# Eight-core Perceiver stack: who multiplies the latent attentions' shares by the inverse sums

## The chip, the cores and the metric

The kernel runs on the 8 cores of one Trainium2 chip, one program on all of them, each core with 8 of the 64 batch rows. The metric is the device time of the slowest core, in microseconds (us). No core waits for another.

## What is computed

Four layers, each a cross attention, a self attention and a feed-forward part, all in float32 on x of 64x32x256. The change lies in the cross attentions of layers 1 and 2, which attend with 16 heads to 257 context rows of width 64:

```
scores = einsum('bhsr,bhlr->bhsl', q_r, k_r)     # 32 rows x 257 keys, each head
attn   = softmax(scores, axis=-1)
ctx_c  = einsum('bhsl,bld->bhsd', attn, kv_r)
out    = einsum('bhsl...->bsm', ...)             # through w_kc_kv and Wo, joined ahead
```

(The last line stands for two more products with weights.) Layer 1 (`L1x`) turns queries and context with rotary tables first; layer 2 (`L2x`) uses the context that is turned already.

## The kernel before

The program has four levels, each a block of its own with semaphores of its own; an all-engine barrier within the core stands between them. Within a level each engine (TensorE, ScalarE, VectorE, GpSimd, SyncE for transfers) has one instruction stream. It is made of the pieces that the functions add with `@block.gpsimd` and the like, in the order in which the functions are called, and runs in that order alone. A `wait_ge` at the head of a stream holds all that comes behind it.

Level 2 holds L1x, L1a (slot attention) and L1f (mixture of experts). Level 3 holds L2x, L2a (the wide self attention) and L2f (a feed-forward part with 4-bit weights).

`latent_attention_block` (line 1784) does either latent attention. A core has 256 rows, two tiles of 128. A tile has 8 units, one for each batch row and half of the heads; a unit is two groups `g` of 128 rows (4 heads by 32 positions) by 257 keys. Over a tile, each engine goes through its own hand-written steps, lagged by units:

- TensorE: scores of unit k (line 1960), transposes of the shares of unit k-2 (line 1970, waits for `shared`), contexts of unit k-3 (line 1980), way out (line 1939) twice a tile.
- VectorE: the negated maximum of each score row of unit k (line 2082), the reciprocal of the sums of unit k-1 (line 2087) and a wait for it, the two multiplications of the shares by it in place (line 2091, 128x256 each), the last key's row added to the context of unit k-3 (line 2095).
- ScalarE: exponentials of unit k with their sums (line 2029), copies of the transposed shares (line 2042).

Score banks are three, `pr` buffers for the shares eight, so that four units can be at hand.

GpSimd's stream around it: in level 2, `contexts.rotate` (line 3229) turns the context rows, then line 2770 of L1a follows. In level 3, the cast of a bias table (line 2363, from `WideBiases`), then `LoraWeights` (line 3262), which waits for all loads of L2f and makes the up weights out of their 4-bit values (lines 2410 and 2412), then the memset of line 2487 in L2a, which waits for the end of L2x, and L2a's rotary sums (line 2493). The down weights' pair of 2410 and 2412 comes later, within L2a. What L2f's first pair makes is used first by line 2440, near the end of L2a.

SyncE issues the loads of level 3 in the order L2a_biases, L2a, L2f (line 3260), some 12 MB, then waits for the end of L2x before it loads L3x and L3a (line 3272).

```python
class LoraWeights:
        @level.block.gpsimd
        def _(pool):
            self.scale(pool, 0)
    def scale(self, pool, n):
        pool.wait_ge(self.W.arrived, self.W.count)
        self.nc.gpsimd.tensor_scalar(q.bitcast(F32), q, -7.5, None, ALU.add).then_inc(self.centred, 1)
        pool.wait_ge(self.centred, n + 1)
        self.nc.gpsimd.tensor_tensor(w, w, q.bitcast(F32), ALU.mult).then_inc(self.scaled, 1)
# in build, lines 3261 to 3263
                biases = WideBiases(nc, env, level, own, 4, H // 4)
                lora = LoraWeights(nc, env, level)
                latent_attention_block(nc, env, level, d, "L2x", False, biases.split)
```

Of the kernel before, what the change touches and what calls it, by code (L numbers as in the profile page):

```python
# [24 lines left out]
ALU = mybir.AluOpType  # L25
# [3 lines left out]
P = 128  # L29
# [5 lines left out]
TILES = BC * S // P  # L35
# [1742 lines left out]
def over_units(tile):  # L1778

    for t in range(TILES + 1):  # L1780
        tile(t, t % 2, t > 0, t < TILES)


def latent_attention_block(nc, env, level, d, tag, rotate, aside=None, contexts=None):
# [5 lines left out]
    with ExitStack() as ctx:  # L1790
# [18 lines left out]
        PR = 8  # L1809
        pr = [L.sb(f"pr{j}", [P, KEYS]) for j in range(PR)]  # L1810
        pT = two("pT", [P, 2, 2, P])
        st = L.sb("st", [P, 3, 16])
# [15 lines left out]
        block = L.open()  # L1828
        if not rotate:
            L.row_scales(env)  # L1830
        UNITS = 8
# [11 lines left out]
        def bank_of_big(h):  # L1843
            return p_s[0][:, :] if h % 2 else p_a[:, :]
# [6 lines left out]
        def bank_of_context(at):  # L1851
            return p_a if at[1] % 2 else p_c

        def unit(s, lane, k, back, here):

            if k >= s:
                return (lane, k - s) if here else None
            return (1 - lane, k - s + UNITS) if back else None

        def batch(k):  # L1860
            return k % BT

        def half(k):
            return k // BT

        def score_bank(lane, g):
            return p_s[(g + lane) % 3]
# [131 lines left out]
        def _(act):  # L1999
# [48 lines left out]
                front(s)  # L2048
            over_units(tile)

        @block.vector
        def _(dve):
            def norm(n):
                nc.vector.tensor_scalar(xn[n][:, :], x[:, n, :], env["mv"][:, n, 0:1], env["rstd"][:, n, :],
                                        ALU.subtract, ALU.mult).then_inc(xn_ready, 1)

            def turn_head(h):
                f, e = h // 2, h % 2
                dve.wait_ge(big_psum, h + 1)
                if f > 1:  # L2060
                    dve.wait_ge(q_psum, f - 1)
                a = bank_of_big(h).rearrange("p (j t n) -> p j t n", j=2, t=TILES)
                out = qr[f % 2][:, :, e, :].rearrange("p j (t n) -> p j t n", t=TILES)
                for t in range(TILES):
                    last = nc.vector.tensor_tensor(out[:, 0:2, t, :], a[:, 0:1, t, :].to_broadcast([P, 2, P]),
                                                   tabQ[:, 0:2, :], ALU.mult)
                last.then_inc(turned, 1)
                nc.vector.tensor_tensor(out[:, 2, :, :], a[:, 1, :, :], tabQ[:, 2:3, :].to_broadcast([P, TILES, P]),
                                        ALU.mult).then_inc(turned, 1)

            def front(s):
                if rotate and 0 < s <= H:
                    turn_head(s - 1)

            def tile(t, lane, back, here):
                for k in range(UNITS if here else END):
                    n = UNITS * t + k
                    if here:
                        for e in range(2):
                            g = 2 * k + e  # L2080
                            dve.wait_ge(scores, 16 * t + g + 1)
                            nc.vector.tensor_reduce(st[:, 0, g:g + 1], score_bank(lane, g)[:, 0:KEYS], AX.X, ALU.max,  # L2082
                                                    negate=True).then_inc(maxed, 1)
                    if at := unit(1, lane, k, back, here):
                        g = 2 * at[1]
                        dve.wait_ge(exped, 2 * n)
                        nc.vector.reciprocal(st[:, 2, g:g + 2], st[:, 1, g:g + 2]).then_inc(inverse, 1)
                        dve.wait_ge(inverse, n)
                        for e in range(2):
                            p = pr[(g + e) % PR][:, 0:2 * P]  # L2090
                            nc.vector.tensor_scalar(p, p, st[:, 2, g + e:g + e + 1], None, ALU.mult).then_inc(shared, 1)  # L2091
                    if at := unit(3, lane, k, back, here):
                        b, u = batch(at[1]), half(at[1])
                        dve.wait_ge(c_psum, n - 2)
                        nc.vector.tensor_scalar(cT[at[0]][:, 4 * u:4 * u + 4, S * b:S * b + S],
                                                bank_of_context(at)[:, 0:P].rearrange("p (a n) -> p a n", a=4),
                                                kvT[at[0]][:, b, KEYS - 1:KEYS], None, ALU.add).then_inc(cT_ready, 1)
                    if k == 4 and back:
                        dve.wait_ge(y_psum, t)
                        nc.vector.tensor_tensor(x[:, t - 1, :], x[:, t - 1, :], p_f[:, 0:D], ALU.add).then_inc(y_added, 1)  # L2100
                        dve.wait_ge(y_added, t)
                        nc.vector.bn_stats(env["stats"][:, t - 1, :], x[:, t - 1, :]).then_inc(x_out, 1)

            if rotate:
                dve.wait_ge(W.arrived, W.count)
            else:
                dve.wait_ge(L.rows_scaled, 1)
                for n in range(TILES):
                    norm(n)
            if aside:  # L2110
                aside(dve)
            for s in range(FRONT):
                front(s)
            over_units(tile)
            dve.wait_ge(x_out, TILES)
            L.done(x_out, TILES)
# [1014 lines left out]
def build(nc, d, out):  # L3131

    with ExitStack() as ctx:
# [87 lines left out]
        with ExitStack() as sems, ExitStack() as own, ExitStack() as moe:  # L3221
            level = Level(nc, sems)
            for name, width in (("wqk", 2 * H * 64), ("ws", H * 64), ("wv", H * P), ("wg", H * P)):
                W["L1a"].room(own, "left", name, [P, DC, width], source=d[f"L1a_{name}"])
            W["L1a"].room(own, "left", "gn", [P, 1], source=d["L1a_gn"])
            with nc.Block() as level.block:
                contexts.load_turning(level.block, d, latent1)
                loads(level, "L1a")
                contexts.rotate(level)
                latent_attention_block(nc, env, level, d, "L1x", True, contexts=contexts)  # L3230
                latent1.close()
                W["L1a_out"].room(moe, "right", "wo", [P, H, D], source=d["L1a_wo"])
                W["L1f"].room(moe, "right", "wg", [P, DC, 8], source=d["L1f_wg"])
                W["L1f"].room(moe, "right", "w1", [P, DC, 8 * P], source=d["L1f_w1"])
                W["L1f"].room(moe, "right", "w2", [P, 8, D], source=d["L1f_w2"])
                W["L1f"].room(moe, "right", "before", [P, 8, 8], source=d["c_before"])
                loads(level, "L1a_out", "L1f", ready=[level.done])
                slot_attention_block(nc, env, level, d, "L1a")
                moe_block(nc, env, level, d, "L1f")
                bring_root(level)  # L3240
            between_levels(level)
# [250 lines left out]
```

## Time and profile before

| | |
|---|---|
| median of 2 runs | 645.48 us (643.31 and 647.65) |
| the profiled execution | 647.65 us |
| its span on core 7, the slowest | 645.9 us |
| spans of the 8 cores | 612.8 to 645.9 us |
| TensorE busy | 544.8 us, 84% |
| VectorE busy | 353.4 us, 55% |
| ScalarE busy | 206.2 us, 32% |
| GpSimd busy | 145.5 us, 23% |

PE is TensorE's matmuls, PEld its weight loads (they overlap PE), DVE VectorE, ACT ScalarE, POOL GpSimd, SPq the issue of a transfer by SyncE. L2091 is line 2091 of the kernel. A row of a timeline gives the start in us from the beginning of the core's span, the duration in us, the engine, line, operation, what is written and read with the sizes, how many were merged into the row, and in brackets the idle time before with what ended it. Where several are merged, the duration is that of all of them. The clock of TensorE has two levels here, 2.4 GHz (1.00 in a table) and 1.2 GHz (0.5).

### The profile page before, as it was taken

How to read it: one execution, taken by the hardware profiler on the slowest of the kernel's cores; microseconds unless marked ns; L12 is line 12 of the kernel's file. 1: busy time of each engine (PE TensorE's matmuls, PEld its weight loads, DVE VectorE, ACT ScalarE, POOL GpSimd, SP SyncE). 2: the span in 40 equal slices, each digit the busy share in tenths (PEclk: the TensorE clock that was granted, in tenths of full speed). 3: DMA queues.
4: the chain of work that ended last, by engine and by line, in shares of the span. 5: the costliest groups of instructions: out<-in, count | busy, mean ns of one | idle time of the engine just before them, and what ended most of it. 6: DMA issues, size and time to landing. Idle time of an engine off the chain costs nothing. (4 is left out here: it accounts for less than half of the span.)

```text
span 645.9 us, 7983 instructions; the slowest of 8 cores (612.8 to 645.9 us)
## 1 busy us (share of the span) xinstructions
PE 544.8 (84%) x3028; PEld 389.3 (60%) x3028; DVE 353.4 (55%) x753; ACT 206.2 (32%) x502; POOL 145.5 (23%) x105
## 2 busy tenths in 40 slices
PE   3967879899899799899997778994879999984853
PEld 2545657677566655877575356662776867753532
DVE  2747932234468165424543528686588973447446
ACT  3334432422366322330222125561002213132233
POOL 2500020039300010020002000015274586710003
PEclk9988956999989988788867788896789997897767
DMA  8993524397000420000000008970700400000000
GB/s 234 277 311 136 192 92 126 96 291 259 1 1 2 176 88 1 0 1 1 0 1 0 1 5 253 336 229 0 209 1 0 131 2 0 1 0 1 0 1 17
DMA packets 17582, 56.08 MB, mean 87 GB/s; under 512 B 4144, under 2 KB 7888, under 8 KB 15112
## 3 DMA queue, kind: packets, MB, share of 16 engines
q1 hardware_dynamic: 12648, 44.69, 21.8%
q10 hardware_dynamic: 4896, 10.89, 5.4%
q8 instruction: 24, 0.39, 0.3%
q14 instruction: 14, 0.11, 0.1%
HBM read 55.31 MB, written 0.26 MB: 86 GB/s over the span
## 5 line engine op out<-in xcount | busy, mean ns | idle before, releaser
L2650 DVE TENSOR_TENSOR L2a_t<-L2a_p_p,L2a_rope 64x512 f32<-64x512 f32 (+1 forms) x48 | 33.1, 690 | 9.1 <-PE L2a_p_p L2544 7.8
L2778 POOL TENSOR_TENSOR L1a_og<-L1a_og,L1a_row 128x512 f32<-128x512 f32 x8 | 8.1, 1040 | 111.1 <-DVE L1a_row L3073 111.1
L2493 POOL TENSOR_TENSOR L2a_qk<-L2a_t 128x512 f32<-128x512 f32 x16 | 21.3, 1334 | 30.8 <-DVE L2a_t L2650 30.8
L1590 POOL TENSOR_TENSOR L3f_sum<-L3f_act,L3f_powers 128x512 f32<-128x512 bf16 x4 | 5.7, 1435 | 67.3 <-DVE L3f_powers L1672 67.3
L2921 PE MATMUL L1a_p_f<-L1a_out_wo,L1a_oT 128*128 128x256 f32 x64 | 18.5, 454 | 1.8 <-ACT L1a_oT L2977 1.5
L2091 DVE TENSOR_SCALAR L2x_pr<-L2x_pr,L2x_st 128x256 f32<-128x256 f32 x32 | 19.2, 643 | 0.6
L2613 ACT COPY L2a_v<-L2a_p_p 128x512 f32<-128x512 f32 x8 | 4.7, 581 | 45.8 <-PE L2a_p_p L2565 45.8
L2029 ACT ACTIVATE L2x_pr<-L2x_p_s,L2x_st 128x257 f32<-128x257 f32 x32 | 15.0, 474 | 12.3 <-DVE L2x_st L2082 12.2
L2029 ACT ACTIVATE L1x_pr<-L1x_p_s,L1x_st 128x257 f32<-128x257 f32 x32 | 14.9, 473 | 11.8 <-DVE L1x_st L2082 11.6
L2544 PE MATMUL L2a_p_p<-L2a_xT,L2a_wq 128*128 128x128 f32 x128 | 18.5, 303 | 0.0
L2544 PEld LDWEIGHTS L2a_p_p<-L2a_xT,L2a_wq 128*128 128x128 f32 x128 | 16.9, 212 | 2.2 <-issue 2.2
L1970 PE MATMUL L2x_p_T<-ident,L2x_pr 128*128 128x128 f32 x64 | 11.9, 311 | 7.3 <-DVE L2x_pr L2091 7.3
L125 ACT ACTIVATE rstd<-row_moments,eps 128x2 f32<-128x2 f32 x12 | 3.5, 296 | 44.0 <-DVE row_moments L120 44.0
L2921 PEld LDWEIGHTS L1a_p_f<-L1a_out_wo,L1a_oT 128*128 128x128 f32 x64 | 14.3, 229 | 5.4 <-issue 2.1
L2082 DVE TENSOR_REDUCE L1x_st<-L1x_p_s 128x1 f32<-128x257 f32 x32 | 12.1, 420 | 9.9 <-PE L1x_p_s L1960 9.5
L2625 ACT ACTIVATE L2a_oT<-L2a_p_p,L2a_bv 128x128 f32<-128x128 f32 x32 | 8.8, 379 | 26.6 <-PE L2a_p_p L2583 26.6
L2790 PE MATMUL L1a_p<-L1a_wg,L1a_xT 128*128 128x512 f32 x32 | 17.3, 703 | 0.0
L2816 PE MATMUL L1a_p<-L1a_xT,L1a_wqk 128*128 128x128 f32 x128 | 16.2, 293 | 1.1 <-ACT L1a_xT L2934 1.1
L2790 PE MATMUL L1a_p<-L1a_wv,L1a_xT 128*128 128x512 f32 x32 | 17.2, 699 | 0.0
L2816 PEld LDWEIGHTS L1a_p<-L1a_xT,L1a_wqk 128*128 128x128 f32 x128 | 15.8, 207 | 1.7 <-ACT L1a_xT L2934 1.7
L3004 DVE SCALAR_TENSOR_TENSOR L1a_abd<-L1a_p,mask 128x512 f32<-128x512 f32 x16 | 11.0, 692 | 10.4 <-PE L1a_p L2838 10.4
L2770 POOL TENSOR_SCALAR L1a_out_wo<-L1a_out_wo,L1a_gn 128x4096 f32<-128x4096 f32 x1 | 3.7, 3682 | 57.5 <-DMA L1a_out_wo<-in_L1a_wo 57.5
(539 smaller groups left out, 1396.4 us busy)
## 6 DMA issues: line engine op xcount, KB each, us to landing
L1xw_slot<-in_L2x_joins ACTq DMA_DIRECT2D x16, 256.0 KB, 2.9
L1xw_slot<-in_L2x_joins ACTq DMA_DIRECT2D x8, 480.0 KB, 3.6
L1x_wq<-in_L1x_wq SPq DMA_DIRECT2D x1, 2048.0 KB, 12.8
L1x_wc<-in_L1x_wc SPq DMA_DIRECT2D x1, 2048.0 KB, 23.2
L1a_wqk<-in_L1a_wqk SPq DMA_DIRECT2D x1, 2048.0 KB, 13.2
L1a_wv<-in_L1a_wv SPq DMA_DIRECT2D x1, 2048.0 KB, 22.8
L1a_wg<-in_L1a_wg SPq DMA_DIRECT2D x1, 2048.0 KB, 25.2
L1a_out_wo<-in_L1a_wo SPq DMA_DIRECT2D x1, 2048.0 KB, 7.7
```

What stands on the lines that cost most here:

```text
L1970: last = nc.tensor.transpose(p_T[at[1] % 2][:, e, c, :], pr[g % PR][:, c * P:(c + 1) * P], ident[:, :])
L2029: nc.scalar.activation(pr[g % PR][:, :], score_bank(lane, g)[:, 0:KEYS], ACT.Exp, bias=st[:, 0, g:g + 1], accum_out=st[:, 1, g:g + 1]).the ...
L2082: nc.vector.tensor_reduce(st[:, 0, g:g + 1], score_bank(lane, g)[:, 0:KEYS], AX.X, ALU.max, negate=True).then_inc(maxed, 1)
L2091: nc.vector.tensor_scalar(p, p, st[:, 2, g + e:g + e + 1], None, ALU.mult).then_inc(shared, 1)
L2493: nc.gpsimd.tensor_tensor(qk[:, f // N, G * (f % N):G * (f % N) + G, :], t1[f % 2][:, :, :], t2[f % 2][:, :, :], ALU.add).then_inc(qk_read ...
L2544: last = nc.tensor.matmul(bank[:, g, :], w[:, k, h * P:(h + 1) * P], xT[:, k, :], start=False, stop=(k == DC - 1 and g == G - 1), skip_gro ...
L2625: last = nc.scalar.activation(oT[:, h, :], p_p[n % 3][:, g, :], ACT.Identity, bias=bv[:, h:h + 1])
L2650: nc.vector.tensor_tensor(out[r, :, :], bank[src, :, :], rope[src, tab:tab + 1, :].to_broadcast([rows, G, P]), ALU.mult).then_inc(swapped, 1)
L2790: last = nc.tensor.matmul(out, xT[:, k, :], weights[:, k, cols], start=(k == 0), stop=(k == DC - 1))
L2816: last = nc.tensor.matmul(bank(QK + f)[:, c * P:(c + 1) * P], wqk[:, k, (4 * f + c) * P:(4 * f + c + 1) * P], xT[:, k, :], start=(k == 0), ...
L2921: last = nc.tensor.matmul(p_f[:, 0:D], oT[:, h, :], wo[:, h, :], start=(h == 0), stop=(h == H - 1))
L3004: nc.vector.scalar_tensor_tensor(dst[:, 4 * n:4 * n + 4, :], bank(i + n)[:, :].rearrange("p (a b) -> p a b", a=4), scale, mask01[:, :].uns ...
```

## The change

In both latent attentions the two multiplications of a unit go from VectorE's stream to a new piece of GpSimd's. The new piece is written inside `latent_attention_block`, so it stands in GpSimd's stream where that function is called. It waits for the reciprocals by the semaphore `inverse`. VectorE's wait for its own reciprocal goes with them. Nothing else is changed; `shared` counts as before.

```diff
@@ -2048,6 +2048,15 @@
                 front(s)
             over_units(tile)
 
+        @block.gpsimd
+        def _(pool):
+            for n in range(TILES * UNITS):
+                pool.wait_ge(inverse, n + 1)
+                for e in range(2):
+                    g = 2 * (n % UNITS) + e
+                    p = pr[g % PR][:, 0:2 * P]
+                    nc.gpsimd.tensor_scalar(p, p, st[:, 2, g:g + 1], None, ALU.mult).then_inc(shared, 1)
+
         @block.vector
         def _(dve):
             def norm(n):
@@ -2085,10 +2094,6 @@
                         g = 2 * at[1]
                         dve.wait_ge(exped, 2 * n)
                         nc.vector.reciprocal(st[:, 2, g:g + 2], st[:, 1, g:g + 2]).then_inc(inverse, 1)
-                        dve.wait_ge(inverse, n)
-                        for e in range(2):
-                            p = pr[(g + e) % PR][:, 0:2 * P]
-                            nc.vector.tensor_scalar(p, p, st[:, 2, g + e:g + e + 1], None, ALU.mult).then_inc(shared, 1)
                     if at := unit(3, lane, k, back, here):
                         b, u = batch(at[1]), half(at[1])
                         dve.wait_ge(c_psum, n - 2)
```

## Rows read from the trace of the kernel before

**Rows 1.** Cores: span of each and its mean granted clock

```profile
core 6: 642.1 us, clock 0.853
core 7: 645.9 us, clock 0.847
```

**Rows 2.** Windows of core 7: busy time by engine in each; columns as headed

```profile
core 7: us, PE busy (x) PEld busy (x) DVE busy (x) ACT busy (x) POOL busy (x), PEclk, DMA share, GB/s
174.00:184.00 10.00, 9.20 (x45) 5.42 (x43) 6.65 (x23) 6.57 (x23) 0.00 (x0) 0.66 0.00 0
184.00:216.90 32.90, 31.41 (x246) 20.74 (x242) 22.43 (x78) 19.58 (x61) 0.00 (x0) 1.00 0.01 1
...
433.70:443.70 10.00, 2.91 (x21) 2.00 (x19) 9.96 (x4) 0.87 (x2) 9.88 (x2) 0.79 0.00 0
443.70:451.30 7.60, 6.00 (x26) 4.27 (x26) 1.94 (x6) 1.87 (x2) 0.00 (x0) 0.60 0.00 0
451.30:530.00 78.70, 71.39 (x431) 57.36 (x432) 63.29 (x79) 10.62 (x27) 46.50 (x27) 0.93 0.24 70
530.00:570.00 40.00, 39.23 (x160) 30.51 (x159) 14.79 (x29) 10.09 (x27) 24.99 (x21) 0.87 0.00 0
```

**Rows 3.** Timeline of GpSimd on core 7, around the end of L2x

```profile
433.72 5.38 POOL L2410 TENSOR_SCALAR L2f_qu<-L2f_qu 128x2048 f32<-128x2048 int32 x1 [43.47 <-DMA L2f_bd<-in_L2f_bd]
439.18 4.50 POOL L2412 TENSOR_TENSOR L2f_su<-L2f_su,L2f_qu 128x2048 f32<-128x2048 f32 x1
451.32 1.80 POOL L2487 MEMSET L2a_pbd<- 128x2048 f32 x1 [7.64 <-DVE stats L2102]
```

**Rows 4.** Timeline of core 7: L2x's first shares, its stall and its end

```profile
400.52 0.62 DVE L2091 TENSOR_SCALAR L2x_pr<-L2x_pr,L2x_st 128x256 f32<-128x256 f32 x2
...
400.93 0.70 PE L1970 MATMUL L2x_p_T<-ident,L2x_pr 128*128 128x128 f32 x4
...
433.88 9.96 DVE L2091 TENSOR_SCALAR L2x_pr<-L2x_pr,L2x_st 128x256 f32<-128x256 f32 x2
...
450.83 0.43 DVE L2102 BATCH_NORM_STATS2 stats<-x_rows 128x6 f32<-128x256 f32 x1
```

**Rows 5.** Timeline of core 7: L1x's first transposes and its last statistics

```profile
176.97 1.11 PE L1970 MATMUL L1x_p_T<-ident,L1x_pr 128*128 128x128 f32 x4
...
216.44 0.43 DVE L2102 BATCH_NORM_STATS2 stats<-x_rows 128x6 f32<-128x256 f32 x1
```

**Rows 6.** Timeline of core 7: a unit of L1x in its steady part

```profile
191.55 0.70 PE L1960 MATMUL L1x_p_s<-kvT,L1x_qT 64*128 64x257 f32 x4
...
192.29 0.76 DVE L2082 TENSOR_REDUCE L1x_st<-L1x_p_s 128x1 f32<-128x257 f32 x2 [1.99 <-PE L1x_p_s L1960]
...
192.96 0.16 DVE L2087 RECIPROCAL L1x_st<-L1x_st 128x2 f32<-128x2 f32 x1
...
193.15 0.62 DVE L2091 TENSOR_SCALAR L1x_pr<-L1x_pr,L1x_st 128x256 f32<-128x256 f32 x2
...
193.36 0.70 PE L1960 MATMUL L1x_p_s<-kvT,L1x_qT 64*128 64x257 f32 x4
...
194.00 0.66 PE L1970 MATMUL L1x_p_T<-ident,L1x_pr 128*128 128x128 f32 x4
```

**Rows 7.** Costliest groups of GpSimd on core 7: busy, mean ns | idle before

```profile
L2770 POOL TENSOR_SCALAR L1a_out_wo<-L1a_out_wo,L1a_gn 128x4096 f32<-128x4096 f32 x1 | 3.7, 3682 | 57.5 <-DMA L1a_out_wo<-in_L1a_wo 57.5
...
L707 POOL TENSOR_TENSOR L0f_g<-L0f_h 128x256 f32<-128x256 f32 x1 | 0.7, 727 | 12.0 <-ACT L0f_h L851 12.0
```

**Rows 8.** Timeline of core 7: how fast GpSimd follows VectorE

```profile
458.89 2.13 DVE L2650 TENSOR_TENSOR L2a_t<-L2a_p_p,L2a_rope 128x512 f32<-128x512 f32 x3 [5.62 <-PE L2a_p_p L2544]
...
461.10 1.27 POOL L2493 TENSOR_TENSOR L2a_qk<-L2a_t 128x512 f32<-128x512 f32 x1 [7.98 <-DVE L2a_t L2650]
```

**Rows 9.** Timeline of GpSimd on core 6, around the end of L2x

```profile
441.42 4.50 POOL L2412 TENSOR_TENSOR L2f_su<-L2f_su,L2f_qu 128x2048 f32<-128x2048 f32 x1
452.63 1.80 POOL L2487 MEMSET L2a_pbd<- 128x2048 f32 x1 [6.72 <-DVE stats L2102]
```

## The prediction

> **What bounds the kernel now.** I read the cores first [rows 1]: core 7 sets the time, 645.9 us of span in an execution of 647.65 us, so 1.75 us lie outside it. The medians shown stand at 645.48 us, 2.2 us under that execution. The sum below is made against 647.65; 2.2 come off at the end. Core 6 is only 3.8 us shorter, so it has to move with core 7 for the forecast to hold.
>
> Next the table of windows of core 7 [rows 2]. In the steady part of the first latent attention (184 to 216.9) TensorE is busy 31.41 of 32.90 us at a granted clock of 1.00 (2.4 GHz), VectorE 22.43, GpSimd nothing. GpSimd is free here, and VectorE isn't the bound; TensorE is. The second latent attention is not the same picture: from 433.7 to 443.7 TensorE does 2.91 us of work in 10 while GpSimd works 9.88.
>
> The timeline of GpSimd [rows 3] says what that is. After 43.47 us of waiting for the last weight of L2f, it subtracts 7.5 from 2048 int32 columns (5.38 us) and multiplies the scales in (4.50 us): 433.72 to 443.68. This pair comes from `LoraWeights`, built in line 3262, ahead of `latent_attention_block(..., "L2x")` in line 3263. An engine runs its pieces in the order in which they are written down. Its next instruction, the memset of line 2487, waits for the end of the second attention. So GpSimd's queue has one gap in the stage where the attention needs it, and a 43 us wait stands at its head.
>
> The rows of the stage itself [rows 4] show the first transposes at 400.93, two multiplications by the inverse sums taking 9.96 us together at 433.88 (beside GpSimd's pair; 0.62 us is usual [rows 6]), to 443.84, and the last statistics at 450.83.
>
> **The change, part by part.**
>
> *Removed:* 64 multiplications of VectorE, two per unit, 0.62 us per unit, and its wait for the reciprocal. 32 units times 0.62 are 19.8 us of VectorE's time. Their worth is read from one unit [rows 6]: the scores start at 191.55 and again at 193.36, a period of 1.81 us, and TensorE's matmuls (scores, transposes at 194.00) show no idle before them. TensorE fills the period, so I count the relief at nothing. If VectorE were paired with TensorE as a bound, a gap ahead of the scores would show; none does.
>
> *Added to GpSimd:* 64 multiplications of 128x256 with one scalar per partition. No row has this shape. The start cost comes from the two-input products: 0.727 us for 256 columns [rows 7], 4.50 us for 2048 [rows 3], so (4.50 - 0.727)/1792 = 2.1 ns a column and 0.727 - 0.54 = 0.19 us for the start. The nearest in kind is the one with a per-partition scalar [rows 7]: (3.68 - 0.19)/4096 = 0.85 ns a column. So m = 0.19 + 0.22 = 0.41 us, which I take as it has the same operands. Lower bound 0.22 us (no start cost); upper bound the two-input product, 0.727 us. The subtraction on int32 columns [rows 3], 5.38 us for 2048, would give 0.19 + 0.65 = 0.84 us; it converts from int32, which nothing here does, so it stays a far bound. Waking costs little: VectorE's three products end at 461.02 and GpSimd starts at 461.10 [rows 8], 0.08 us.
>
> *Does it fit a unit?* Take a unit at rest [rows 6]. The two maxima run 192.29 to 193.05, the reciprocal fills the time to 193.12, and today the shares are done at 193.77; TensorE transposes them from 194.00, those of the second share from about 194.29. On GpSimd the first share is done at 193.20 + m, the second at 193.20 + 2m, and TensorE sees them some 0.09 later. The second binds: 193.29 + 2m must not exceed 194.29, so m may be 0.50 us. At 0.41 nothing is lost. At 0.727 each unit grows by 2 x 0.227 = 0.45 us. The tail of each attention, where nothing else covers the pair, loses some 2 x 0.41 + 0.08 - 0.62 = 0.28 us. The first latent attention therefore moves by 0 to +0.5 us; its GpSimd work ahead (turning the context) is over before the first shares, as line 3229 is written first and the scores wait for it anyway.
>
> The Trainium skill, GPSIMD Engine Reference, section 4.1 (Engine selection), speaks against moves like this one: elementwise work belongs on VectorE, GpSimd is about twice as slow with two inputs, and roughly at line rate with one. By its two-input case the sum would be rival A's, 693 us, by its one-input case mine; the row with a scalar operand [rows 7] is on the one-input side.
>
> *Moved, in the second attention.* The new piece is written after the pair of line 2400 and before line 2487. The first shares of L2x, due at 400.52 now, can start no sooner than 443.68. Behind the waiting instruction on TensorE stand, in order, the scores of unit 3 and all contexts; ScalarE then waits for scores and transposes, VectorE for the scores of unit 3. Only units 0 to 2 have their exponentials. Nothing else of the level can fill in: L2a begins with the rows that L2x writes. So TensorE idles some 43 us. SP's loads of L3x and L3a wait for the end of L2x too; they take a few us and are needed far later, so they cost nothing.
>
> From the first transposes to the last statistics an undisturbed stage takes 176.97 to 216.87, 39.9 us on this core [rows 5]. That template has its own slow start: 174 to 184 ran at a granted clock of 0.66 [rows 2]; I expect the same after the idle time. After the change: 443.68 + 0.08 + 0.41 + 0.09 = 444.26 for the first transposes, + 39.9 = 484.2. Now the stage ends at 450.83 + 0.43 = 451.26. The difference is +32.9 us.
>
> Check by the other way: the first transposes move from 400.93 to 444.26, +43.3; the stall of 433.88 to 443.84 no longer falls within the stage, 0.62 - 9.96 = -9.3; the end (443.7 to 451.3) no longer runs at clock 0.60 [rows 2]: of its 6.00 us of TensorE work, at a mean of 0.60, up to 40% or 2.4 us go. That makes +31.6 to +34.0, which holds +32.9.
>
> The stall of today comes from two engines in each other's way: two multiplications of VectorE, 0.31 us each in its pace [rows 6], took 9.96 us beside GpSimd's pair. By the Trainium skill, SBUF — State Buffer, section Who interferes with whom, the two share a port pair as an exclusive lock, held for a whole instruction; the trace agrees, as both of VectorE's end with GpSimd's. The change takes VectorE's side of it away, which is the -9.3 above, and by no reading more.
>
> *Core 6* [rows 9]: its pair ends at 445.92 and its L2x at 452.6 (where line 2487 starts). 445.92 + 0.58 + 39.9 = 486.4, so +33.8, and its 642.1 becomes 675.9; core 7's 645.9 becomes 678.8. Core 7 stays last.
>
> *Sum:* 647.65 + 32.9 (L2x) + 0 (L1x) = 680.6 us by the profiled execution; less 2.2 to the median, **678 us**.
>
> **Rivals.**
>
> *A, the dear multiplication.* If m is 0.727 us, each of 32 units grows by 0.45: +14.5 us, 693 us (by the far bound of 0.84, 0.68 a unit and 700 us, which I give 0.02 of this chance). For it: that is the only row of this width on GpSimd. Against it: it has two inputs, and the row with a scalar is more than twice as fast a column. Chance 0.12. It decides from m above 0.50 us.
>
> *B, the clock gives back.* A TensorE that has rested 43 us might be granted more afterwards. Now 451.3 to 530 has 0.93 and 530 to 570 has 0.87 [rows 2]. At 1.00 throughout, 78.7 x 0.07 + 40 x 0.13 = 10.7 us come back: 668 us. Against it: the rest of 7.6 to 10 us seen here was followed by 0.60, not by more. Chance 0.09.
>
> *C, not slower: GpSimd's multiplications come ahead of the pair.* Were the shares of L2x ahead of line 2410 in GpSimd's queue, the stage would run undisturbed from 400.93 to 440.8, and the pair, which is needed first by line 2440 near the end of L2a, would follow. The end moves by -10.4 us: 635 us, within or just at 2% faster. It decides solely by the order of the two pieces; lines 3262 and 3263 speak against it. Chance 0.03.
>
> *D, the relief counts.* If VectorE were what paces the units, both stages would gain, but no more than TensorE's idle time in them, 32.90 - 31.41 = 1.5 us each [rows 2]: 675 us, inside my own range, and so part of my forecast's chance.
>
> **How the numbers follow.** My forecast has 0.76, its own range 672 to 686 (the 4 us between the two runs shown, m from 0.22 to 0.6, 3 us of clock). The whole range reaches to B and A: 668 to 693. About 2% is what a measurement here can tell from no change, that is 13 us; my forecast, A and B all lie above +20 us. Slower 0.96, same 0.03, faster 0.01: what is left is C and what I don't see.
>
> **What would show it.** In the profile after: GpSimd's first multiplication of L2x right at the end of its pair (near 443.7 on core 7), and ahead of it some 43 us in which TensorE waits for GpSimd in line 1970; 64 multiplications of about 0.41 us; the first latent attention still about 40 us long, its transposes without idle time; no VectorE instruction of 5 us near the pair; L2x ending near 484, and everything behind it as long as before. I am wrong if the L2x shares start before the pair, if transposes in L1x wait for GpSimd in each unit (then A), or if L2a and the stages behind it shrink (then B).

## The result, and the profile after

| | before | changed |
|---|---|---|
| median | 647.68 us (12 runs, 637.59 to 677.68) | 692.17 us (14 runs, 676.20 to 726.51) |
| ratio | | 1.056, 95% interval 1.048 to 1.064 |
| profiled execution: slowest core | 645.9 us (core 7) | 692.5 us (core 3) |
| VectorE, GpSimd busy | 353.4, 145.5 us | 328.8, 203.6 us |

Some executions run in a slower state, in which half of the cores show a lower granted clock or the time lies over 1.5% above the fastest; the ratio above, and the times, ratios and counts of runs given for the experiments below, leave these out, while the medians of this table take all runs.

Slower, as forecast: 678 us against the 645.48 us shown first is a ratio of 1.050, the measured one 1.056, some 36 us. The measured ratio rests on two runs of the changed kernel (676.20 and 678.71 us). The medians of all runs are 44.5 us apart, and the range of 668 to 693 holds the 692.17 at its upper end. In twelve runs the median of before stands 2.2 us above that of the two shown.

The waits of core 3 in the second latent attention, longest first (who waited, for whom: us in total, times, longest):

```profile
DVE L2x_st L2091 <- PE L2x_p_s L1960: 53.2, 14, 44.7
PEld L2x_p_T L1970 <- POOL L2x_pr L2058: 48.5, 11, 42.9
ACT L2x_pT L2042 <- PE L2x_p_T L1970: 45.7, 3, 43.0
PE L2x_p_T L1970 <- POOL L2x_pr L2058: 45.1, 9, 42.5
POOL L2f_qu L2415 <- DMA L2f_bd<-in_L2f_bd: 42.7, 1, 42.7
```

TensorE, VectorE and ScalarE stand behind one wait, and the last row names its root: GpSimd's first instruction of the pair (line 2410 before, 2415 now) is waiting for the weights of L2f. The timeline where it ends:

```profile
439.10 5.38 POOL L2415 TENSOR_SCALAR L2f_qu<-L2f_qu 128x2048 f32<-128x2048 int32 x1 [42.69 <-DMA L2f_bd<-in_L2f_bd]
444.56 4.49 POOL L2417 TENSOR_TENSOR L2f_su<-L2f_su,L2f_qu 128x2048 f32<-128x2048 f32 x1
449.03 3.62 POOL L2058 TENSOR_SCALAR L2x_pr<-L2x_pr,L2x_st 128x256 f32<-128x256 f32 x4
...
450.01 0.69 PE L1970 MATMUL L2x_p_T<-ident,L2x_pr 128*128 128x128 f32 x2 [42.48 <-POOL L2x_pr L2058]
```

It answers to [rows 3, 4]: the first shares come right behind the pair. The surprise is their length, 3.62 us for four. The costliest groups of GpSimd have it for both attentions (busy, mean ns | idle before):

```profile
L2058 POOL TENSOR_SCALAR L1x_pr<-L1x_pr,L1x_st 128x256 f32<-128x256 f32 x32 | 29.1, 923 | 22.2 <-DVE L1x_st L2096 22.2
L2058 POOL TENSOR_SCALAR L2x_pr<-L2x_pr,L2x_st 128x256 f32<-128x256 f32 x32 | 29.1, 923 | 11.0 <-DVE L2x_st L2096 11.0
```

0.923 us each, where VectorE took 0.35 (median of 32 in line 2091). And TensorE waits for them, as the timeline of L1x on the same core shows against the undisturbed unit of [rows 6]:

```profile
194.16 0.70 PE L1960 MATMUL L1x_p_s<-kvT,L1x_qT 64*128 64x257 f32 x4
194.90 0.76 DVE L2091 TENSOR_REDUCE L1x_st<-L1x_p_s 128x1 f32<-128x257 f32 x2 [2.19 <-PE L1x_p_s L1960]
...
195.57 0.15 DVE L2096 RECIPROCAL L1x_st<-L1x_st 128x2 f32<-128x2 f32 x1
195.82 3.63 POOL L2058 TENSOR_SCALAR L1x_pr<-L1x_pr,L1x_st 128x256 f32<-128x256 f32 x4 [2.21 <-DVE L1x_st L2096]
...
196.89 0.41 PE L1970 MATMUL L1x_p_T<-ident,L1x_pr 128*128 128x128 f32 x2 [0.21 <-ACT L1x_pT L2042]
...
197.70 0.44 PE L1970 MATMUL L1x_p_T<-ident,L1x_pr 128*128 128x128 f32 x2 [0.40 <-POOL L1x_pr L2058]
...
198.06 0.66 PE L1980 MATMUL L1x_p_c<-L1x_pT,kvN 128*64 128x128 f32 x8
...
198.65 0.70 PE L1960 MATMUL L1x_p_s<-kvT,L1x_qT 64*128 64x257 f32 x4
...
199.29 0.66 PE L1970 MATMUL L1x_p_T<-ident,L1x_pr 128*128 128x128 f32 x4
199.39 0.76 DVE L2091 TENSOR_REDUCE L1x_st<-L1x_p_s 128x1 f32<-128x257 f32 x2 [0.27 <-PE L1x_p_s L1960]
...
200.31 1.82 POOL L2058 TENSOR_SCALAR L1x_pr<-L1x_pr,L1x_st 128x256 f32<-128x256 f32 x2 [0.86 <-DVE L1x_st L2096]
```

The stalls come in every second unit: one unit's transposes wait, the next one's (199.29) don't. GpSimd makes four multiplications in a row, then rests 0.86 us. Two units take 200.31 - 195.82 = 4.49 us instead of 3.62.

From the timelines of all 8 cores, in us, the mean over the cores. L1x goes from its first transposes to its last statistics, L2x from the first instruction of VectorE in line 120 of its level to that of L2a, L2a from there to that of L2f, the rest from there to the end. The kernels of the experiments stand beside them:

| kernel | L1x | L2x | L2a | rest |
|---|---|---|---|---|
| before | 39.1 | 64.2 | 97.4 | 95.8 |
| changed | 44.7 | 101.5 | 98.8 | 95.6 |
| only L1x on GpSimd | 44.1 | 63.5 | 99.5 | 93.9 |
| only L2x on GpSimd | 38.7 | 100.7 | 99.8 | 94.6 |
| changed, pair behind the shares | 44.2 | 60.6 | 104.0 | 96.1 |
| before, pair behind the shares | 38.1 | 55.3 | 103.0 | 93.3 |
| before, pair split | 37.8 | 53.5 | 97.5 | 93.8 |
| two operations, pair split | 37.9 | 54.0 | 97.6 | 93.9 |
| two operations, pair ahead | 38.0 | 93.8 | 96.1 | 95.5 |

L2x grew by 37.3 us and L1x by 5.6, together 42.9; nothing behind them gave anything back. In each of the two profiled executions a pair of cores (6 and 7 before, 2 and 3 changed) also spent some 22 us more than the others between the two attentions, in stages that the table doesn't hold. The growth is not theirs: L2x takes 62.7 us on cores 0 to 3 and 65.6 on cores 4 to 7 before, 101.4 and 101.7 with the change.

### The profile page after: what moved, and what is told of

Read it like the earlier page. It is cut to its first block and busy times, and to the rows that moved or that the text cites. A ratio compares the mean times of both kernels' runs of the same rounds, so it can differ in the third digit from the quotient of the medians.

```text
span 692.5 us, 7983 instructions; the slowest of 8 cores (659.6 to 692.5 us)
## 1 busy us (share of the span) xinstructions
PE 546.4 (79%) x3028; PEld 388.2 (56%) x3028; DVE 328.8 (47%) x689; ACT 207.0 (30%) x502; POOL 203.6 (29%) x169
## 5 line engine op out<-in xcount | busy, mean ns | idle before, releaser
L1970 PE MATMUL L2x_p_T<-ident,L2x_pr 128*128 128x128 f32 x64 | 13.6, 317 | 45.8 <-POOL L2x_pr L2058 45.1
L1970 PEld LDWEIGHTS L2x_p_T<-ident,L2x_pr 128*128 128x128 f32 x64 | 7.4, 154 | 53.8 <-POOL L2x_pr L2058 48.5
L2091 DVE TENSOR_REDUCE L2x_st<-L2x_p_s 128x1 f32<-128x257 f32 x32 | 12.2, 420 | 53.2 <-PE L2x_p_s L1960 53.2
L2058 POOL TENSOR_SCALAR L1x_pr<-L1x_pr,L1x_st 128x256 f32<-128x256 f32 x32 | 29.1, 923 | 22.2 <-DVE L1x_st L2096 22.2
L2058 POOL TENSOR_SCALAR L2x_pr<-L2x_pr,L2x_st 128x256 f32<-128x256 f32 x32 | 29.1, 923 | 11.0 <-DVE L2x_st L2096 11.0
L2042 ACT COPY L2x_pT<-L2x_p_T 128x512 f32<-128x512 f32 x16 | 9.4, 585 | 45.7 <-PE L2x_p_T L1970 45.7
L2091 DVE TENSOR_REDUCE L1x_st<-L1x_p_s 128x1 f32<-128x257 f32 x32 | 12.2, 420 | 13.6 <-PE L1x_p_s L1960 13.6
L2821 PE MATMUL L1a_p<-L1a_xT,L1a_wqk 128*128 128x128 f32 x128 | 17.7, 309 | 1.1 <-ACT L1a_xT L2939 1.1
L2821 PEld LDWEIGHTS L1a_p<-L1a_xT,L1a_wqk 128*128 128x128 f32 x128 | 17.3, 223 | 1.7 <-ACT L1a_xT L2939 1.7
L2415 POOL TENSOR_SCALAR L2f_qu<-L2f_qu 128x2048 f32<-128x2048 int32 x1 | 5.4, 5381 | 42.7 <-DMA L2f_bd<-in_L2f_bd 42.7
```

What stands on the lines that cost most here:

```text
L1970: last = nc.tensor.transpose(p_T[at[1] % 2][:, e, c, :], pr[g % PR][:, c * P:(c + 1) * P], ident[:, :])
L2042: nc.scalar.copy(pT[at[1] % 2][:, :, :, :], p_T[at[1] % 2][:, :, :, :]).then_inc(pT_ready, 1)
L2058: nc.gpsimd.tensor_scalar(p, p, st[:, 2, g:g + 1], None, ALU.mult).then_inc(shared, 1)
L2821: last = nc.tensor.matmul(bank(QK + f)[:, c * P:(c + 1) * P], wqk[:, k, (4 * f + c) * P:(4 * f + c + 1) * P], xT[:, k, :], start=(k == 0), ...
```

## The experiments

Theory 1: about 33 us are the wait at the head of GpSimd's queue, the rest of the growth is the multiplication, which costs TensorE some 5 us in each attention. Rivals: the multiplication explains it all (theory 2); the rest gives TensorE clock back (theory 3); VectorE's relief is worth something.

### The wait, the multiplication, and each attention alone

The pair is moved behind the shares by calling it at the end of the attention's GpSimd piece instead of in the constructor (with VectorE multiplying, behind a wait for the last share):

```diff
-        @level.block.gpsimd
-        def _(pool):
-            self.scale(pool, 0)
...
+            if late:
+                late(pool)
...
-                latent_attention_block(nc, env, level, d, "L2x", False, biases.split)
+                latent_attention_block(nc, env, level, d, "L2x", False, biases.split, late=lambda pool: lora.scale(pool, 0))
```

> The changed kernel, with the first pair of L2f's weight work (two GpSimd instructions, 5.38 and 4.50 us) written behind the shares of the second latent attention instead of ahead of them. Theory 1 (the head of the queue): of the growth, some 37 us come from the shares of L2x waiting behind the pair, which itself waits about 42 us for its loads. With the pair behind, L2x goes from the first statistics of the level to its last in about 62 us (64 on the mean core before, 101 after), and the kernel stands within 1% of the kernel before: about +5 us for each attention by the slow multiplication, -9.3 us for the stall that VectorE had beside the pair. Theory 2 (the slow multiplication accounts for it all, the pair is only where it shows): L2x stays near 100 us and the ratio near 1.05.

Measured: 646.8 us (2 runs) beside 638.8 before (6 runs), ratio 1.013, interval 0.999 to 1.026. L2x falls from 101.5 to 60.6 us, though each multiplication still takes 0.926 us. Theory 2 is out. The wait was the order of two pieces of code. But the kernel stands 8 us above before instead of about 1, and the table says where: L2a takes 104.0 us. The timeline of core 2 shows why:

```profile
438.44 4.49 POOL L2415 TENSOR_TENSOR L2f_su<-L2f_su,L2f_qu 128x2048 f32<-128x2048 f32 x1
...
439.22 5.60 DVE L2658 TENSOR_SCALAR L2a_xn<-x_rows,row_moments,rstd 128x256 f32<-128x256 f32 x1
442.87 1.80 POOL L2490 MEMSET L2a_pbd<- 128x2048 f32 x1
...
444.97 0.66 PE L2528 MATMUL L2a_p_f<-ident,L2a_xn 128*128 128x128 f32 x2 [7.71 <-DVE L2a_xn L2658]
```

The pair now meets L2a's first normalisation on VectorE, 5.60 us, which ends (444.82) only after GpSimd's pair and memset (444.67). In the kernel before, that normalisation ran beside the memset alone (core 7):

```profile
452.30 0.96 DVE L2655 TENSOR_SCALAR L2a_xn<-x_rows,row_moments,rstd 128x256 f32<-128x256 f32 x1
```

> The kernel before (VectorE multiplies), with the pair started only when all the shares of L2x are multiplied. Theory 1: the 9.3 us in which two multiplications of VectorE took 9.96 us are gone, each keeps its 0.35 us, the end of L2x is at full clock, and the kernel is 9 to 11 us faster than before (ratio 0.985). Rival: the pair only moves its cost to the start of L2a, where VectorE's row normalisation or GpSimd's memset then waits, and the time stays (ratio 1.00).

The same move with VectorE multiplying: 631.1 us beside 638.8 (2 and 6 runs), a ratio of 0.988 without an interval. L2x falls by 8.9 us to 55.3, the last two share multiplications take 0.62 us again, and the stall of [rows 4] is gone. L2a is 5.6 us longer. The same meeting accounts for 3.0 of them, the normalisation's growth from 0.96 to 3.96 us. The timeline of core 7:

```profile
425.24 5.38 POOL L2412 TENSOR_SCALAR L2f_qu<-L2f_qu 128x2048 f32<-128x2048 int32 x1 [44.06 <-DVE L2x_pr L2097]
...
426.83 0.35 DVE L2101 TENSOR_SCALAR L2x_cT<-L2x_p_a,kvT 128x128 f32<-128x128 f32 x1 [1.68 <-PE L2x_p_a L1980]
...
430.70 4.50 POOL L2414 TENSOR_TENSOR L2f_su<-L2f_su,L2f_qu 128x2048 f32<-128x2048 f32 x1
...
433.12 3.96 DVE L2657 TENSOR_SCALAR L2a_xn<-x_rows,row_moments,rstd 128x256 f32<-128x256 f32 x1
```

VectorE's addition that reads PSUM keeps its 0.35 us beside the pair; the normalisation, SBUF to SBUF, does not. Of the 8.9 us gained in L2x 5.6 are lost again in L2a, so the rival was half right.

The two attentions apart, by a flag in the block:

```diff
+        on_pool = rotate          # or: not rotate
...
+            for n in range(TILES * UNITS if on_pool else 0):
...
+                        if not on_pool:
+                            dve.wait_ge(inverse, n)
```

> GpSimd multiplies in the first latent attention alone, VectorE in the second as before. Theory 1: L1x from its first transposes to its last statistics takes 44.9 us instead of 39.9, L2x is as before; the kernel is 5 us slower (ratio 1.008). Rival (the first attention shifts the cores against one another and so the loads): more than 10 us, seen in L1a or L2x.

> GpSimd multiplies in the second latent attention alone, VectorE in the first as before, the pair ahead of the shares. Theory 1: all but the 5 us of the first attention are here: L2x takes about 101 us on each core instead of 64, the ratio is 1.05 to 1.06, and with the 5 us of the first attention it adds up to the changed kernel. Theory 3 (the long rest gives clock back to L2a and behind): from the end of L2x to the end of the kernel fewer than 190 us instead of 193.

Measured: 646.0 us (4 runs; ratio 1.010, interval 1.001 to 1.019; +7.2 us) and 678.8 us (a single run; +40.0), beside 638.8. Added, the two times make 47 us, against some 36 of the changed kernel; with one and two runs behind two of them that says little. The stages do add up: L1x grows by 5.1 us in the first and L2x by 36.5 in the second, together 41.6, in the changed kernel 42.9. In the second, L2a and the rest take 99.8 + 94.6 = 194.4 us, before 193.2: theory 3 is out. The granted clock over L2a, in the mean over the cores, was 0.94 before, 0.93 in the changed kernel and 0.92 here: the wait of some 40 us was not followed by more clock.

### What the multiplication costs on GpSimd

On the changed kernel with the pair behind the shares:

```diff
-                    nc.gpsimd.tensor_scalar(p, p, st[:, 2, g:g + 1], None, ALU.mult).then_inc(shared, 1)
+                    if rotate:
+                        nc.gpsimd.tensor_scalar(p, p, st[:, 2, g:g + 1], 1.0, ALU.mult, ALU.mult).then_inc(shared, 1)
+                    else:
+                        nc.gpsimd.tensor_tensor(p, p, st[:, 2, g:g + 1].to_broadcast([P, 2 * P]), ALU.mult).then_inc(shared, 1)
```

> On top of the changed kernel with the pair behind the shares: in L1x GpSimd's multiplication gets a second operation (times 1.0), which makes it the form of the row that took 0.85 ns a column; in L2x it is a product of two tensors, the inverse sum broadcast along the row. The results are the same. Measured for the form of the change: 0.92 us. Theory H1 (the count of operations or the operand form sets the price): the two-operation form takes about 0.41 us, the broadcast product 0.73 us as the other two-input products of 256 columns. Theory H2 (what costs is that GpSimd works on short rows in place, whatever the form): both stay near 0.9 us. For the law of the stage, 2 x period = 2.60 us + 2 x price while that is over 3.62: with 0.41 us the first attention returns to 39.9 us from first transposes to last statistics, with 0.73 us the second takes some 42 us, against 44.9 at 0.92.

And with the form kept, rows padded to 264 columns in L1x, two halves of 128 columns in L2x:

> On the same base, the form of the change kept: in L1x the rows of the shares are padded from 257 to 264 columns, so that each buffer starts on a multiple of 32 bytes; in L2x each multiplication is made as two of 128 columns. Theory H3 (the start of the rows is what makes it dear): 0.4 us in L1x, and 0.9 if H3 is wrong. If the price is 0.19 us and 2.8 ns a column, a half takes 0.55 us and L2x grows to some 48 us; if it is mostly a start cost, a half takes 0.8 us and L2x far more.

The costliest groups of GpSimd, of the first of the two kernels and then of the second:

```profile
L2061 POOL TENSOR_TENSOR L2x_pr<-L2x_pr,L2x_st 128x256 f32<-128x256 f32 x32 | 18.8, 613 | 25.6 <-DVE L2x_st L2101 25.6
L2059 POOL TENSOR_SCALAR L1x_pr<-L1x_pr,L1x_st 128x256 f32<-128x256 f32 x32 | 14.9, 478 | 29.8 <-DVE L1x_st L2101 29.8
```

```profile
L2059 POOL TENSOR_SCALAR L1x_pr<-L1x_pr,L1x_st 128x256 f32<-128x256 f32 x32 | 29.1, 923 | 23.4 <-DVE L1x_st L2103 23.4
L2061 POOL TENSOR_SCALAR L2x_pr<-L2x_pr,L2x_st 128x128 f32<-128x128 f32 x32 | 19.3, 602 | 17.7 <-DVE L2x_st L2103 17.7
```

The form decides. A second operation, a multiplication by 1.0 that does nothing, brings 0.923 us down to 0.478. The broadcast product takes 0.613. Both work in place on the same short rows, so H2 is out. Padding changes nothing (923 again), so H3 is out too. The sizes expected of the two forms, 0.41 and 0.73, were off by 0.07 and 0.12. Half the columns take 0.602, so a one-operation multiplication costs (0.923 - 0.602)/128 = 2.5 ns a column and 0.28 us to start, almost the 2.53 ns that the int32 subtraction gives ((5.38 - 0.19)/2048). One run of each kernel was timed, 628.1 and 649.4 us beside 633.2 before (3 runs).

The four prices also show how the units answer. VectorE makes the reciprocal of unit k-1 only behind the maxima of unit k, GpSimd's two multiplications follow it, TensorE's transposes of unit k-1 follow them, and the scores of unit k+2 stand behind those. So the loop from scores to scores spans two units. The timeline of L1x above shows one round: scores 194.16, maxima 194.90, reciprocal 195.57, two multiplications from 195.82, transposes of the second share 197.70, contexts 198.06, scores 198.65. That is 4.49 us, of which 2m = 1.85 are GpSimd's and 2.64 the other steps (2.60 in the law of the expectation). The loop binds when it is longer than the 2 x 1.81 = 3.62 us in which TensorE does its own work for two units. Each unit then pays (2.60 + 2m)/2 - 1.81 = m - 0.51.

From the first transposes to the last statistics an attention took, in the mean over the cores, 37.8 to 39.1 us with VectorE multiplying (L1x, with the pair split and in the kernel before), 37.5 to 39.1 at 0.478 us a share, 40.1 at 0.613, 44.2 to 44.7 at 0.923 and 48.4 at 1.204 (two halves; some 48 were expected). Over some 14 units the law adds 0, 1.4, 5.8 and 9.7 us. Counted from 37.8, the last three measure 2.3, 6.4 (the lower one) and 10.6, each within 1 us of it.

### The split pair, and both costs taken away

The first half of the pair behind L2x's shares, where VectorE has its additions out of PSUM left to make; the second half and the memset behind L2a's first normalisation:

```diff
+            pool.wait_ge(xn_ready, 1)
+            lora.scale(pool, 0, (1,))
             nc.gpsimd.memset(pbd[:], 0.0).then_inc(zeroed, 1)
```

> The kernel before (VectorE multiplies), with the first half of the pair (5.38 us) after the last shares of L2x and the second half (4.50 us) and the memset after L2a's first row normalisation. With the whole pair after the shares, L2x took 55.3 us instead of 64, but the normalisation of L2a then took 3.96 us (0.4 us by itself) and L2a 103.1 us instead of 97.4. Theory 1 (two engines in each other's way, whichever VectorE instruction meets the pair): the normalisation takes 0.4 us again, L2a gets back some 3.5 us of the 5.7, and the kernel is 9 us faster than before (ratio 0.985). Theory 3 (L2a is longer because TensorE comes to it without a rest and is granted less): L2a stays near 103 us although the normalisation is short, ratio 0.99 or above.

Measured: 617.4 us beside 633.2 (2 and 3 runs), a ratio of 0.975 without an interval. The normalisation, on core 0 of a later profile of it, and GpSimd's work around it:

```profile
434.88 0.41 DVE L2661 TENSOR_SCALAR L2a_xn<-x_rows,row_moments,rstd 128x256 f32<-128x256 f32 x1
```

```profile
427.01 5.38 POOL L2413 TENSOR_SCALAR L2f_qu<-L2f_qu 128x2048 f32<-128x2048 int32 x1 [44.03 <-DVE L2x_pr L2097]
435.43 4.51 POOL L2416 TENSOR_TENSOR L2f_su<-L2f_su,L2f_qu 128x2048 f32<-128x2048 f32 x1 [3.04 <-DVE L2a_xn L2661]
```

0.41 us, and L2a is at 97.5 us again, so theory 3 fails. That is all of the 5.6 us, 2 more than expected; the normalisation's own 3.96 - 0.41 = 3.55 are the expected part. The rest may be the clock (a granted 0.95 over L2a on six cores, against 0.89 to 0.90 with the pair whole), which no run separates from the idle time.

With GpSimd multiplying in the two-operation form, in the same place, and with the pair left ahead:

> Both costs of the change taken away: GpSimd multiplies in both attentions in the two-operation form (0.48 us instead of 0.92), the first half of the pair stands behind the shares of L2x and the second behind L2a's first normalisation. Theory 1 (VectorE's relief is worth nothing, as TensorE fills each unit): L2x takes 53 to 56 us and L2a 97 to 99, as where VectorE multiplies with the pair split, and the time is the same as there within 1% (ratio to the kernel before 0.98 to 0.985). Rival (the relief counts): L1x and L2x are each over 1 us shorter than where VectorE multiplies.

> The changed kernel with the two-operation form alone; the pair stays ahead of the shares. This takes the mis-sized price out and leaves the wait. Theory 1: the kernel is 32 to 35 us slower than before (ratio 1.05), some 10 us faster than the change as made; from first transposes to last statistics each attention takes 40 to 40.5 us. Rival: without the slow multiplications the wait shows less than that, because the slow ones had hidden behind it: ratio under 1.04.

> VectorE multiplies, the pair split, once more, on the same chip as the version in which GpSimd multiplies in the two-operation form. Theory 1: the two are within 1% of each other, both at 0.98 to 0.985 of the kernel before. Rival (the relief counts): this one is slower by over 1%.

Beside 624.9 us before (5 of 19 runs): 622.4 us with both costs gone (7 of 10), 670.8 with the pair ahead (3 of 4), 618.8 for VectorE with the pair split once more (5 of 10). The ratios are 0.995 (interval 0.989 to 1.000), 1.070 (1.062 to 1.077) and 0.993 (0.984 to 1.003). They rest on the lowest five of nineteen times of before, down to 618.97, while the median of all nineteen is 636.51.

So the time of the slowest core does not say well what the wait alone costs. It gives 46 us, the medians of all runs (671.16 and 636.51) give 34.7, and 32 to 35 were expected. The rival, a ratio under 1.04, is not borne out either way. The stage says it with less scatter: L2x grew by 93.8 - 64.2 = 29.6 us. In this execution the weights of L2f came early: GpSimd began its pair 43.9 us after the start of L2x, in the kernel before 45.8 and in the changed one 46.2 (means over the cores). With the loads as late as there, the wait would cost 31 to 32 us, an estimate. The changed kernel gives the same: of its 37.3 us in L2x, 44.1 - 39.1 = 5.0 are its longer stretch from first transposes to last statistics, which leaves 32.3. The attentions themselves took 38.0 and 39.1 us with the pair ahead, not the 40 to 40.5 expected.

> VectorE multiplies, the pair split, timed in five rounds, since the ratio of 0.993 (interval 0.984 to 1.003) left open whether it beats the kernel before, while its medians stood 11 to 12 us lower. Theory 1: L2x of 53 to 56 us instead of 64 must show, ratio 0.98 to 0.985. Rival: the 10 us come back in the stages behind, ratio 0.99 to 1.00.

> GpSimd multiplies in the two-operation form, the pair split, timed in five rounds beside the version in which VectorE multiplies. Theory 1: the same time within 0.5%, since TensorE fills the units in both (VectorE's relief was worth 0.5 us in L1x). Rival (the relief counts): over 1% faster than it.

630.6 us (3 runs; ratio 0.989, interval 0.977 to 1.000) and 629.1 us (2 runs; ratio 0.984, 0.971 to 0.996), beside 638.2 before (5 runs). L2x took 55.5 and 54.2 us in these executions, against 64.2 before. All the ratios of the split versions lie under 1, at 0.975 to 0.995, but of their four intervals three end at 1.000 or above and one at 0.996. So they seem to beat the kernel before by one or two per cent, which these runs don't settle; what is clear is the 9 to 11 us less in L2x. Whether GpSimd or VectorE multiplies makes no difference that shows: 622.4 against 618.8 us, and 629.1 against 630.6.

## Why the prediction was right, and where not

**The place of the wait** held: first transposes right behind the pair (450.01 on core 3, 449.05 being its end), 42.5 us of TensorE waiting in line 1970, VectorE's stall gone, no give-back behind. The pair moved behind the shares took 41 us out of L2x, which shows the cause. The step's size, +32.9 us by the template, came out as 29.6 us in L2x when the slow multiplication was taken out, or 31 to 32 with equally late loads. In the changed kernel L2x grew by 37.3, of which 5.0 are the next step's error.

**The sum** came nearer than its terms. The forecast had +32.9 us, all of it in L2x and nothing in L1x. The stages grew by 42.9, since each attention paid 5 to 6 us for a multiplication that was taken to cost nothing. That the ratio 1.056 lies so near 1.050 is in part luck: it stands on two runs, and the medians of all runs give 1.069.

**The price of a multiplication** failed, in the step "The nearest in kind is the one with a per-partition scalar ... So m = 0.19 + 0.22 = 0.41 us". It measured 0.923 us, outside both bounds that I kept and above the far one of 0.84. The row of 0.85 ns a column has two operations, the change's instruction has one, and the step does not look at the count. The row that I set aside since "it converts from int32" was the one of the same form. Its 2.53 ns a column are the 2.5 measured without any conversion, so the conversion adds nothing that shows. With the price went two of the signs that the prediction named: 64 multiplications of about 0.41 us, and a first attention of about 40 us whose transposes never wait.

**Does it fit a unit?** The threshold, 0.50 us, held: 0.478 fits and 0.613 doesn't quite. The slope failed, in "each unit grows by 2 x 0.227 = 0.45 us". I let each unit pay twice the excess. The loop spans two units, so each pays once, m - 0.51. At 0.923 my slope would have made 2 x 0.42 x 32 = 27 us, the loop makes 0.41 for some 14 units of each attention, 11.5 us in both; 5.6 were measured in L1x and 5.0 in L2x.

**Rival A** had the mechanism, with about half the right excess over the threshold (0.227 for 0.41 us) and twice the right slope, two errors that partly cancel. Its sign, transposes in L1x that wait for GpSimd, appeared in every second unit. The stages' 42.9 us lie between the forecast's 32.9 and A's 47.4. That A's 693 us lie by the median of all runs, 692, says little.

**The relief of VectorE** was rightly counted at nothing. With the pair split, L1x took 37.8 us with VectorE and 37.9 with GpSimd in the two-operation form. On the best cores it took 37.46 and 36.91, so the relief is worth 0.5 us there at most.

**Rival B**, the clock: nothing came back. **Rival C**, the shares ahead of the pair: the order in the code decided, as read. Its price was tried with VectorE multiplying: of the 10.4 us, 8.9 arrive in L2x, and L2a takes 5.6 of them back unless its normalisation is kept clear of the pair.

**Core 7 stays last** failed: core 3 was last, at a mean granted clock of 0.821 and with 22 us more in the stages between the attentions than most others; before it was cores 6 and 7 that had those. The change does not touch those stages, so which core is last hardly depends on it; why it is one pair of cores or another no run shows.

## What to carry to other kernels

An instruction handed to an idle engine inherits the whole queue of that engine: before moving it, write down what stands ahead of it there and what that waits for. Take its price from a row with the same number of operations and the same operand kinds, not the nearest width. And where two engines' steps are lagged, write the loop out until it closes before charging a delay per unit.

## What was not expected of the hardware

- GpSimd's one-operation multiplication by a per-partition scalar took 0.923 us for 128x256 float32, the same with a second operation by 1.0 only 0.478, and a product with the scalar broadcast 0.613. Why the form of one operation is the dear one stays open.
- A VectorE normalisation of 128x256 with operands in SBUF, 0.41 us by itself, took 5.60 and 3.96 us when GpSimd's pair and memset were running, and 0.96 beside the memset alone, while VectorE's addition out of PSUM kept its 0.35 us. The Trainium skill, SBUF — State Buffer, section Who interferes with whom, exempts VectorE instructions with at most one SBUF input outside the two-port modes from the lock; the addition's rows agree. Whether the normalisation ran in a two-port mode no run here shows.
